# The transpose of x1 in a fused attention and FFN kernel: from VectorE blocks and small transfers to TensorE

### What is the reference?

```python
# x: (8, 1024, 256); attention with 16 heads of 16; FFN width 1024
x = layernorm(x + causal_linear_attention(x, w_qkv, w_out))     # x1
w = softmax(top_k(logits, 32))                                  # for each FFN layer
W1 = einsum('k,kir,kro->io', w, fc1_A[idx], fc1_B[idx])         # 256 x 1024
W2 = einsum('k,kir,kro->io', w, fc2_A[idx], fc2_B[idx])         # 1024 x 256
x = layernorm(x + gelu(x @ W1) @ W2)
```

### What does the change do?

The block transposes and the 16 transfers of each group go. TensorE transposes `x1_group` instead, with eight transposes against the identity for each group, into two PSUM banks: banks 0 and 1 for group 0, ahead of the last four factor pairs of fc 1, and banks 4 and 5 for group g+1, between the two layers of group g. ScalarE and VectorE read x1T from PSUM, and VectorE's split of the next group moves from behind the second tile of the second layer to ahead of the first.

```diff
             def copy_x1(g):
+                sp.wait_ge(x1_ready, (g + 1) * GROUP)
                 if starts_late(g):
-                    sp.wait_ge(x1_turned, g)
-                sp.wait_ge(x1_ready, (g + 1) * GROUP)
+                    sp.wait_ge(x1T_psum, 2 * g)
                 sp.dma_start(x1_group, stream[:, bass.ds(g * GROUP, GROUP), :]).then_inc(x1_copied, 16)
-            def place_blocks(g):
-                sp.wait_ge(x1_turned, g + 1)
-                block = P // 4
-                for a in range(4):
-                    for b in range(4):
-                        src, to = (m[i * block:(i + 1) * block].rearrange("p (m b c) -> p m b c", m=GROUP * KT, b=4)
-                                   for m, i in ((x1_blocks, a), (x1T_flat, b)))
-                        sp.dma_start(to[:, :, a, :], src[:, :, b, :]).then_inc(x1T_landed, 16)
...
-            def move_x1T(g):
-                act.wait_ge(x1T_landed, 256 * (g + 1))
+            def move_x1T(g, first_bank):
                 for k in range(KT):
-                    copy(x1T_hl[:, 0, k, :].rearrange("p (j n) -> p j n", j=GROUP), x1T[:, k], ACT.Copy).then_inc(x1T_high, 1)
+                    act.wait_ge(x1T_psum, 2 * g + k + 1)
+                    copy(x1T_hl[:, 0, k, :], bank[first_bank + k], ACT.Copy).then_inc(x1T_high, 1)
...
             for s in range(SLOTS):
                 split_factors(1, ROUNDS - 1, s)
-            move_x1T(0)
+                if s == 0:
+                    move_x1T(0, 0)
...
-            def turn_blocks(g):
-                dve.wait_ge(x1_copied, 16 * (g + 1))
-                if starts_late(g):
-                    dve.wait_ge(x1T_landed, 256 * g)
-                nc.vector.transpose(x1_blocks, x1_group.rearrange("p t d -> p (t d)")).then_inc(x1_turned, 1)
...
             for s in range(SLOTS):
                 split_factors(1, ROUNDS - 1, s)
-            split_x1T(0)
+                if s == 0:
+                    split_x1T(0, 0)
...
+                if has_next:
+                    split_x1T(g + 1, 4)
                 for j in range(GROUP):
...
-                    if j == 1 and has_next:
-                        split_x1T(g + 1)
...
-                if has_third:
-                    turn_blocks(g + 2)
...
+            def transpose_x1(g, first_bank):
+                pe.wait_ge(x1_copied, 16 * (g + 1))
+                for k in range(KT):
+                    for j in range(GROUP):
+                        last = nc.tensor.transpose(bank[first_bank + k][:, j * P:(j + 1) * P],
+                                                   x1_group[:, j, k * P:(k + 1) * P], const("ident"))
+                    last.then_inc(x1T_psum, 1)
...
-            with pe.Fori(1, ROUNDS) as n:
+            with pe.Fori(1, ROUNDS - 1) as n:
                 for s in range(SLOTS):
                     add_pair(1, n, s, False)
+            transpose_x1(0, 0)
+            for s in range(SLOTS):
+                add_pair(1, ROUNDS - 1, s, False)
...
                     pe.wait_ge(w2_low, 2)
+                if has_next:
+                    transpose_x1(g + 1, 4)
                 for j in range(GROUP):
```

More of the change, by code:

```diff
@@ L145, in build_program @@
         x1_group = scratch[:, 2:4].rearrange("p a b -> p (a b)").rearrange("p (t d) -> p t d", t=GROUP)
-        x1_blocks = feat[:, 0:4, :].rearrange("p a d -> p (a d)")
-        x1T_flat = v_parts[:].rearrange("p a b d -> p (a b d)")[:, 0:KT * GROUP * P]
-        x1T = x1T_flat.rearrange("p (j k n) -> p k j n", j=GROUP, k=KT)
         x1T_hl = wqkv_hl[:].rearrange("p a k n -> p (a k n)")[:, 0:2 * KT * GROUP * P]\
@@ L196, in build_program @@
              "w2_high", "w2_low", "var1_ready", "rstd1_ready"))
-        (x1_ready, x1_copied, x1_turned, x1T_landed, x1T_high, x1T_low, h_psum, h_act, h_low, y2_psum, y2_small, y2_added,
+        (x1_ready, x1_copied, x1T_psum, x1T_high, x1T_low, h_psum, h_act, h_low, y2_psum, y2_small, y2_added,
          stats2_ready, var2_ready, rstd2_ready, result_ready, stored) = (sem(n) for n in (
-             "x1_ready", "x1_copied", "x1_turned", "x1T_landed", "x1T_high", "x1T_low", "h_psum", "h_act",
+             "x1_ready", "x1_copied", "x1T_psum", "x1T_high", "x1T_low", "h_psum", "h_act",
              "h_low", "y2_psum", "y2_small", "y2_added", "stats2_ready", "var2_ready", "rstd2_ready", "result_ready",
@@ L325, in _ @@
                     gather(1, r * SLOTS + s, s, False)
-            place_blocks(0)
             result_out = out.rearrange("(g t p) d -> g p t d", t=GROUP, p=P)
@@ L331, in group_step @@
                     copy_x1(g + 2)
-                    place_blocks(g + 2)
                 sp.wait_ge(result_ready, g + 1)
@@ L338, in _ @@
             copy_x1(1)
-            place_blocks(1)
             group_loop(sp, group_step)
@@ L583, in group_step @@
                 if has_next:
-                    move_x1T(g + 1)
+                    move_x1T(g + 1, 4)
             group_loop(act, group_step)
@@ L776, in normalise1, with split_x1T @@
                                             rstd1[:, bass.ds(t, 1)], ALU.subtract, ALU.mult).then_inc(x1_ready, 1)
-            def turn_blocks(g):
-                dve.wait_ge(x1_copied, 16 * (g + 1))
-                if starts_late(g):
-                    dve.wait_ge(x1T_landed, 256 * g)
-                nc.vector.transpose(x1_blocks, x1_group.rearrange("p t d -> p (t d)")).then_inc(x1_turned, 1)
-            def split_x1T(g):
+            def split_x1T(g, first_bank):
                 for k in range(KT):
                     dve.wait_ge(x1T_high, 2 * g + k + 1)
-                    high, low = (x1T_hl[:, i, k, :].rearrange("p (j n) -> p j n", j=GROUP) for i in range(2))
-                    nc.vector.tensor_tensor(low, x1T[:, k], high.bitcast(F32), ALU.subtract).then_inc(x1T_low, 1)
+                    nc.vector.tensor_tensor(x1T_hl[:, 1, k, :], bank[first_bank + k], x1T_hl[:, 0, k, :].bitcast(F32),
+                                            ALU.subtract).then_inc(x1T_low, 1)
             for s in range(SLOTS):
@@ L811, in _ @@
                     normalise1(0)
-            turn_blocks(0)
             with dve.Fori(1, ROUNDS - 1) as n:
@@ L853, in group_step @@
                         normalise1(g + 2)
-                    if j == 1 and has_next:
-                        split_x1T(g + 1)
                 dve.wait_ge(stats2_ready, (g + 1) * GROUP)
                 moments(stats2, moments2, 2 + 2 * g, mean2, var2, var2_ready)
-                if has_third:
-                    turn_blocks(g + 2)
             normalise1(1)
-            turn_blocks(1)
             group_loop(dve, group_step)
```

### What does the profiler show before the change?

One profiled execution on the slowest core, in us unless ns is written; L12 is line 12 of the kernel. 1 busy time (PEld: TensorE's weight loads), 2 busy tenths in 40 slices (PEclk: granted clock), 3 DMA queues, 4 the chain that ended last, 5 costly groups with the idle time before them and its releaser, 6 DMA issues.

```text
span 973.1 us, 36119 instructions
## 1 busy us (share of the span) xinstructions
PE 884.1 (91%) x14136; PEld 756.6 (78%) x14136; DVE 687.4 (71%) x1521; ACT 561.8 (58%) x1294; POOL 346.2 (36%) x408
## 2 busy tenths in 40 slices
PE   3899979979799897999969998999999999999996
PEld 2688768868688786888757797888888888888885
DVE  5788767858678586788745665777776777777764
ACT  3687757858577586778745555444444444444441
POOL 3677656757567576677642000000000000000000
PEclk9999989989899899999989999999999999999999
DMA  6422212212222122122028984222222223222211
GB/s 174 109 54 68 59 46 59 61 46 58 53 52 68 42 64 53 52 61 62 23 58 211 225 223 102 62 68 68 69 69 69 77 75 86 65 65 65 65 43 44
DMA packets 115299, 74.72 MB, mean 77 GB/s; under 512 B 75364, under 2 KB 108772, under 8 KB 115172
## 3 DMA queue, kind: packets, MB, share of 16 engines
q1 hardware_dynamic: 115172, 72.77, 29.0%
HBM read 39.18 MB, written 8.39 MB: 49 GB/s over the span
## 4 chain that ended last, share of the span: by engine, by line
issue 63%; POOL 15%; ACT 14%; PE 5%; DMA 2%; DVE 1%; POOLq 1%; SPq 0%; ACTq 0%; DVEq 0%
POOL scratch L352 6%; POOL qT L372 4%; ACT v_pairs L443 4%; ACT scratch L458 3%; POOL w_hl L363 3%; ACT qT_heads L489 2%; PE psum L875 2%; ACT w_hl L424 2%; ACT qT_heads L488 2%; PE psum L952 1%; DMA v_parts<-v_parts 1%; POOL stream L386 1%; PE psum L974 1%; DMA slot<-w_qkv 1%; DMA xT_in<-xT 1%
## 5 line engine op out<-in xcount | busy, mean ns | idle before, releaser
L875 PE MATMUL psum<-wqkv_hl,w_hl 128*128 128x512 f32 (+1 forms) x1536 | 358.7, 383 | 22.6 <-DVE wqkv_hl L611 9.5
L875 PEld LDWEIGHTS psum<-wqkv_hl,w_hl 128*128 128x128 f32 x1536 | 270.4, 196 | 74.2 <-issue 22.4
L1113 PE MATMUL psum<-w_hl,split_store 128*128 128x512 f32 x512 | 181.6, 399 | 0.0
L414 POOL TENSOR_TENSOR rstd<-var,exponent 128x4 f32<-128x4 f32 x16 | 16.1, 1008 | 434.9 <-DVE var L682 434.9
L578 ACT ACTIVATE split_store<-psum 128x512 fp32r<-128x512 f32 x128 | 76.8, 600 | 141.3 <-PE psum L875 141.3
L1115 PE MATMUL psum<-w_hl,split_store 128*128 128x256 f32 x512 | 143.8, 281 | 0.0
L840 DVE TENSOR_TENSOR split_store<-scratch,split_store 128x512 fp32r<-128x512 f32 x128 | 85.9, 685 | 45.2 <-ACT scratch L582 45.2
L1113 PEld LDWEIGHTS psum<-w_hl,split_store 128*128 128x128 f32 x512 | 96.2, 188 | 23.9
L1065 PE MATMUL psum<-split_store 128*128 128x256 f32 (+1 forms) x576 | 94.2, 326 | 4.4 <-DVE split_store L768 4.4
L1115 PEld LDWEIGHTS psum<-w_hl,split_store 128*128 128x128 f32 x512 | 96.7, 189 | 0.7
L1065 PEld LDWEIGHTS psum<-split_store 128*128 128x128 f32 x576 | 83.1, 193 | 15.5 <-DVE split_store L768 4.3
(11 more groups left out here) (96 smaller groups left out, 1504.5 us busy)
## 6 DMA issues: line engine op xcount, KB each, us to landing
slot<-factors SPq DMA_DIRECT2D x64, 320.0 KB, 4.5
xT_in<-xT SPq DMA_DIRECT2D x64, 128.0 KB, 3.1
stream<-x SPq DMA_DIRECT2D x64, 128.0 KB, 3.0
v_parts<-v_parts SPq DMA_DIRECT2D x128, 64.0 KB
scratch<-stream SPq DMA_DIRECT2D x16, 512.0 KB, 3.0
v_parts<-feat SPq DMA_DIRECT2D x256, 32.0 KB, 1.9
out<-stream SPq DMA_DIRECT2D x16, 512.0 KB, 2.9
slot<-w_qkv SPq DMA_DIRECT2D x2, 384.0 KB, 4.1
```

The source lines that it names most:

```text
L875: product = mm(to, left[a], right[b], start=start and first and i == 0, stop=(last and i == 2) or not start, skip_group_check=not start)
L1113: mm(to.rearrange("p (a n) -> p a n", a=2), high, w2_hl[:, :, f, :], start=(f == 0), stop=True, skip_group_check=True)
```

### What were the times without the change?

| | |
|---|---|
| time, median of 3 | 973.51 us |
| profiled execution: its time, its span | 975.18 us, 973.1 us |
| TensorE busy | 884.1 us (91%) |
| VectorE busy | 687.4 us (71%) |
| ScalarE busy | 561.8 us (58%) |
| GpSimd busy | 346.2 us (36%) |
| mean granted clock of TensorE | 0.973 |
| transfers v_parts<-feat (`place_blocks`) | 256 of 32 KB, 1.9 us to landing |
| transfers scratch<-stream (`copy_x1`) | 16 of 512 KB, 3.0 us to landing |

### Faster or slower?

Slower: a run takes 0.54% more time than it did.

| | before | after |
|---|---|---|
| time, median | 972.64 us (7 executions, 969.39 to 975.18) | 978.18 us (7, 975.53 to 979.50) |
| ratio | | 1.0054, 95% interval 1.0033 to 1.0076 |
| profiled execution: its time, its span | 975.18 us, 973.1 us | 972.85 us, 971.0 us |

The account below looks back on a forecast made before the run. The prediction took TensorE as the limit, with the removed work hidden behind it: 973.5 us + 14.4 (transposes) - 5.4 (wait and slow clock before group 0) + 0.3 (delayed factor splits) = 982.8 us, range 977.5 to 988.

Parts of the forecast that it names:

- the prediction's range: Whole kernel: 977.5 to 988 us, with chances of 0.04 for faster, 0.07 for the same, 0.89 for slower.
- What the change takes off VectorE and the transfer queue: Loop of groups: a 1.25 us block transpose and 16 transfers of about 10.5 us, hidden behind TensorE; removal pays nothing.
- The price of a transpose: TensorE, loop of groups: about 0.11 us each, 0.9 us for eight, 14.4 us for sixteen groups.
- 0.06 us for each: Rival price: eight transposes cost only their columns in one pass, 7.7 us in all, time about 975 us.
- 0.14 us and more: Rival price per transpose, the way up: back-to-back weight loads that don't hide.
- Its group of 22.7 us: Repeated stage on TensorE: a group takes about 22.7 us, 48 products in 11.37 us, then the second layer.
- The head: Before and in group 0: 3.8 us of waiting and 1.6 us of slower clock given back, 5.4 us together.
- a stall: Last factor pairs: perhaps 0.3 us lost, as factor splits wait behind the move of the first group.
- the wait for the 10 us of transfers: Before group 0: TensorE idles 3.79 us because the first group's transfers start only after the last gather.
- Its sum: Whole kernel: 973.5 + 14.4 - 5.4 + 0.3 = 982.8 us, slower by 1%.

Follow-up runs that it names:

- a second comparison: The changed kernel, unchanged, timed again against the kernel before: 978.49 us (eight executions), ratio 1.0046 (1.0027 to 1.0064).

### Why the prediction's range held, and the term that it lacked

**The main cause.** The changed kernel is slower, 978.2 us against 972.6 us, because its eight transposes a group run on the one engine that has no slack. They cost 0.87 us a group: 23.17 us from one group's start to the next, against 22.30 us in a kernel that has neither the transposes nor the old path's work in groups 1 to 15, both traces with the other products of TensorE at the same pace. With 0.8 us for the first set that is 15 x 0.87 + 0.8 = 13.9 us in all, and from the first product of group 0 on TensorE never stands still in the traces of the two kernels, so nothing hides it. With the old path kept and the same transposes only added, nothing removed, the kernel took 983.24 us, 1.2% more than before (0.9 to 1.5%). What the change takes off VectorE and the transfer queue was hidden: with that work left out of groups 1 to 15 the time was 0.9998 of the kernel before (0.9977 to 1.0019). The shorter wait before group 0 and the clock that no longer falls behind it give back 5.6 us, less a new stall of 0.3 us, and in the traces the second layer of the changed kernel goes 0.21 us a group quicker, another 3.4 us; that leaves about 5 us.

**The price of a transpose: right.** The prediction took 0.11 us for each, 0.9 us for eight and 14.4 us in all, from pairs of transposes between other products in the attention part. Measured are 0.109 us from start to start, 0.79 us until the next product and 0.08 us more on that product: 13.1 us in groups 0 to 14, which turn the next group's x1, and 0.8 us for the first set, 13.9 us. So neither of the prediction's two other prices came, 0.06 us for each (their columns alone) or 0.14 us and more (loads that don't hide). Its group of 22.7 us was misread, it is 22.51 us, but the sum doesn't use it. The recorded duration of one is 273 ns, which would have given 2.2 us a group; the distance of two starts is what counts. The Trainium skill, "TensorE: Matmul & The Clock Gate", in "Part 4: PE-mode transpose", gives about 275 ns for a 128x128 transpose of bf16 within a kernel. The trace has nearly the same duration for the float32 ones here (273 ns), and shows 0.11 us as the pace of a row of them.

**The head: right.** The prediction gave back 5.4 us for a wait of 3.8 us and a slower clock behind it, less 0.3 us for a stall. Measured: 3.95 us less from the last factor product to group 0 (4.07 before, 0.12 us after), 1.65 us less on the first 48 products, and a stall of 0.30 us. With the transposes of group 0 put back behind the last factor pairs the kernel took 979.4 us, 0.9 us more than the changed one and within the noise of the comparison: TensorE paused for 1.57 us, and the granted clock stayed at 2.4 GHz. So the prediction's reason, the wait for the 10 us of transfers, held, and the new place is the smaller part. In the stretch from 600 to 612 us of that trace the granted clock is 1.00; in the kernel before it is 0.87 behind the pause of 3.8 us.

**What the prediction lacked.** Its sum took the second layer's pace from the kernel before and left it as it was. That is the step that failed. It forecast +9.3 us, and with the measured terms it reads 13.9 + 0.3 - 5.6 = +8.6 us; the changed kernel measured +5.5 us, and +4.3 us in a second comparison. What is missing, 3.1 and 4.3 us, is about what the traces show in the second layer, 3.4 us: it takes 0.21 us less in each of sixteen groups, 10.63 us in place of 10.84 us from the third product to the last. With it the sum is +5.2 us, and the traces give, from the first factor product to the last product, 466.0 and 466.6 us against 460.7, 461.2 and 462.1 us. The measured 978.2 us lie only 0.7 us above the lower end of the range, 977.5 us, and no step of the prediction leads there; that the range held is in part luck.

**Is that gain the change's own?** It doesn't need the transfers removed: the kernel that kept the old path and only added the transposes has them all and is fast (10.63 us). It isn't the place of the code: with two transposes a group the same loop body goes slow and fast in turn. It isn't fixed by the old program either: with a pause of 1.2 us ahead of each group, that went fast in eleven groups of sixteen. What is left is a state of TensorE with two paces, slow (10.84 us) and fast (10.63 us): it can change behind a pause, it changed with every set of two transposes, and otherwise it went on from group to group. What it consists of was not found. In three traces the kernel before was slow throughout and in two the changed one was fast, and the ratios of 1.0054 and 1.0046 fit that pairing (5.0 us of the traces' means is 0.5%) and not equal rhythms (about 0.9%). So the timed executions must mostly have been paired like this, though their paces were not seen. That the change itself brings the fast pace is not shown, and why the kernel before was slow in its three traces is open. Its entry to group 0, a wait of 3.8 us and a fallen clock, doesn't settle it: the kernel without the old path's work in groups 1 to 15 has nearly the same entry (3.7 us) and its trace is fast from group 0 on, while its timed executions, 0.9998 of the kernel before where an all-fast kernel would be at 0.996, can't all have been. And one group of the changed kernel with pauses was slow too.

### What carries over to other kernels?

The eight transposes, quick as they are, cost their full 0.87 us a group here because TensorE had no slack. Before moving hidden work from VectorE and a transfer queue to a full TensorE, multiply its pace (starts, not durations) by the number of groups and set it against the waits that go. When two profiled executions are compared, compare the stretch that the change touches: here the untouched attention part differed by 7.5 us and turned the sign of a 5.5 us effect. And before a difference of half a per cent is put down to a change, see whether the same products run at the same pace in both traces.

### What did the runs show of the hardware?

- A stream of weight loads and products can go at two steady paces at the same granted clock. In the slow one the starts of a 512-column and a 256-column product lie 0.232 + 0.118, 0.241 + 0.120 and 0.235 + 0.114 us apart, over and over (0.353 us a pair on average), in the fast one about 0.232 + 0.115 us (0.347 us). Eleven traces show only these two, and groups of one trace change between them only behind a pause or, with two transposes a group, each time.
- The first product behind transposes starts its successor 0.08 us late: 0.31 us in place of 0.23 us, both with two and with eight transposes ahead of it.
- A pause of 3.8 to 4.0 us before group 0 came with a stretch at a granted clock of 1.2 GHz in each of the three traces of the kernel before (48 products in 12.6 to 13.2 us from the first start to the last, against 10.97 us), and so did a pause of 3.2 us in the kernel with both paths (13.2 us, 0.3 us of it a stall). Pauses of 1.2 and 1.6 us were not followed by one.
- The start of the first factor product, with the attention part unchanged, lies between 495.9 and 505.6 us in eleven traces.
- VectorE's block transposes of one group, 128x1024 elements, took 1.25 us, and what made the old path long was putting the blocks in place, 10.4 to 10.6 us for 16 transfers. The Trainium skill, "VectorE: DVE Perf Modes", in "The three transpose paths", says that VectorE turns 32x32 blocks only, each by itself; the kernel before fits that, with 16 transfers behind each of its 16 block transposes.
